# Four graph layers in one kernel: score rows by transposes, neighbours summed first, single VectorE steps, new orders

## What was changed

- Score rows: `tB` and `tE` were products of the transposed input with a weight that holds the score vector in every column. The score of a node is now one more column of the features (`h` has 130 columns instead of 129), and four transposes of that column, broadcast to 128 columns, make the row.
- Fourth stage: it multiplied by the weight first and then summed over neighbours; now it sums over neighbours first (`ax_D`), and one product with each weight follows (`out_D`).
- Stage A's rows are split into bf16 parts in a tile of half the width, with four transposes instead of eight, and the copy out of PSUM takes 32 partitions at a time.
- VectorE: steps that held several operations that depend on one another are split into steps of one operation each.
- `IN_BANK`, and the orders of the five engines' turns, are new. VectorE's delays are counted from 0 to 4 now, those of TensorE and ScalarE from 1 to 5.

```diff
@@ setup
-                for k, (wx, wt) in enumerate(((wx1, wt1), (wx3, wt3))):
+                for k, wx in enumerate((wx1, wx3)):
                     v.tensor_scalar(wx[:, P:P + 1], psF[:, 0, 2 * k * P:2 * k * P + 1], -(1.0 - SLOPE), None, ALU.mult)
-                    v.tensor_scalar(wt[:], psF[:, 0, (2 * k + 1) * P:(2 * k + 2) * P], -1.0, None, ALU.mult)
+                    v.tensor_scalar(wx[:, P + 1:P + 2], psF[:, 0, (2 * k + 1) * P:(2 * k + 1) * P + 1], -1.0, None, ALU.mult)
@@ TensorE
             def rows_A(g):
-                for k in range(2 * NT):
-                    last = nc.tensor.transpose(at("rowsA").bitcast(BF16)[:, k * P:(k + 1) * P], sp_tiles[k], identb[:])
+                for k in range(NT):
+                    last = nc.tensor.transpose(at("rowsA").bitcast(BF16)[:, k * P:(k + 1) * P], spA[:, k], identb[:])
...
                 def t_row(g):
-                    pe.wait_ge(s[f"xT{n}_ready"], g.now)
+                    pe.wait_ge(s[f"h012{n}_ready"], g.now)
+                    pe.wait_ge(s[f"h3{n}_ready"], g.now)
                     bank_free(g, "t" + n)
-                    mm(at("t" + n), wt[:], xT[:], start=True, stop=True).then_inc(s[f"t{n}_in_psum"], 1)
+                    for j in range(NT):
+                        last = nc.tensor.transpose(at("t" + n)[:, j * P:(j + 1) * P],
+                                                   att[n]["h"][:, j, P + 1:P + 2].to_broadcast([P, P]), ident[:])
+                    last.then_inc(s[f"t{n}_in_psum"], 1)
...
-            def h_D(g):
-                pe.wait_ge(s["xTD_ready"], g.now)
-                bank_free(g, "hD")
-                features("hD", xTD, l2w1[:]).then_inc(s["h1D_in_psum"], 1)
-
-            def agg_D(half):
+            def ax_D(half):
                 def step(g):
                     if half == 0:
-                        pe.wait_ge(s["h1D_ready"], g.now)
-                        pe.wait_ge(s["xTdD_ready"], g.now)
-                        bank_free(g, "aggD")
-                        mm(tiles(at("aggD")), onesb[:], bias_l2, start=True, stop=False, skip_group_check=True)
-                    for i in range(half * NT // 2, (half + 1) * NT // 2):
-                        dst = at("aggD")[:, i * P:(i + 1) * P]
-                        for j in range(NT):
-                            mm(dst, att2_j[:, j, i * P:(i + 1) * P], h1D[:, j], start=False, stop=False,
-                               skip_group_check=True)
-                        last = mm(dst, xTdD[:, i * P:(i + 1) * P], l2w0[:], start=False, stop=True, skip_group_check=True)
+                        pe.wait_ge(s["applied_C"], g.now)
+                        bank_free(g, "axD")
+                    for j in range(half * NT // 2, (half + 1) * NT // 2):
+                        last = mm(at("axD"), xD[:, j], att2_j[:, j], start=(j == 0), stop=(j == NT - 1))
                     if half == 1:
...
+            def out_D(g):
+                pe.wait_ge(s["axT_ready"], g.now)
+                pe.wait_ge(s["xTdD_ready"], g.now)
+                bank_free(g, "outD")
+                mm(tiles(at("outD")), onesb[:], bias_l2, start=True, stop=False, skip_group_check=True)
+                for i in range(NT):
+                    dst = at("outD")[:, i * P:(i + 1) * P]
+                    mm(dst, axT[:, i * P:(i + 1) * P], l2w1[:], start=False, stop=False, skip_group_check=True)
+                    last = mm(dst, xTdD[:, i * P:(i + 1) * P], l2w0[:], start=False, stop=True, skip_group_check=True)
+                last.then_inc(s["outD_ready"], 1)
@@ VectorE: one of the chains; centre_A1, variance_A, split_A, max_A, stats_B, gain_B, y_E and bn_* are split likewise
-            def y_C(g):
+            def q_C(g):
                 dve.wait_ge(s["x2C_in_psum"], g.now)
                 v.tensor_tensor(qC[:], tiles(at("x2")), hgat[:], ALU.add).then_inc(s["qC_ready"], 1)
+
+            def y_C(g):
                 dve.wait_ge(s["qC_ready"], g.now)
@@ ScalarE
-                a.copy(rowsA[:], at("rowsA").bitcast(BF16)).then_inc(s["rowsA_ready"], 1)
+                rows = at("rowsA").bitcast(BF16)
+                a.copy(rowsA[0:32, 0], rows[0:32, 0:N])
+                a.copy(rowsA[32:64, 1], rows[32:64, 0:N]).then_inc(s["rowsA_ready"], 1)
```

More of the change, by code:

```diff
@@ L123, in resnorm_gnn @@
         eps_c = sb("eps_c", [P, 1])
[L124 to L127, removed]
+        wx1 = sb("wx1", [P, P + 2])
+        wx3 = sb("wx3", [P, P + 2])
         bst = sb("bst", [P, 2])
[L130 to L136, removed]
+        biases = sb("biases", [P, 4 * P + 2])
+        hi = sb("hi", [P, 4 * P + 2], BF16)
+        mid = sb("mid", [P, 4 * P + 2], BF16)
+        lo = sb("lo", [P, 4 * P + 2], BF16)
+        brows = sb("brows", [P, 4 * P + 2], BF16)
+        bias_p = brows[:, 0:P + 2]
+        bias_1, bias_2, bias_l2 = (brows[:, P + 2 + k * P:P + 2 + (k + 1) * P].rearrange("p (a d) -> p a d", a=1)
                                    .to_broadcast([P, NT, P]) for k in range(3))
@@ L163, in resnorm_gnn @@
         rA, irA = rirA[:, 0:1], rirA[:, 1:2]
[L164 to L171, removed]
+        rowsA = sb("rowsA", [P, 2, N], BF16)
+        spA = sb("spA", [P, NT, P], BF16)
+        sp_parts = [spA[:].rearrange("p t (a b) -> p t a b", a=4)[:, :, 0:2, k] for k in range(3)]
         r1A = sb("r1A", [P, NT, 2])
@@ L209, in resnorm_gnn @@
         IN_BANK = [
-            [("rowsA", 1), ("tE", 5), ("sumA", 0), ("sqA", 0), ("x2", 3)],
[4 rows of a table removed]
-            [("xTE", 5), ("h012E", 5), ("aggD", 4), ("aggE", 5)],
-            [("pairA1", 1), ("h3B", 2), ("pE0", 5), ("pE3", 5)],
-            [("xTD", 4), ("tB", 2), ("pE1", 5)],
+            [("sumA", 1), ("sqA", 1), ("pairA2", 1), ("pB1", 2)],
+            [("aggA", 2), ("pairA0", 1), ("pE0", 5), ("aggE", 5)],
+            [("xTD", 4), ("h3B", 2), ("tB", 2)],
+            [("xTE", 5), ("h3E", 5), ("gin", 3), ("h012B", 2), ("pE2", 5), ("x2", 3)],
+            [("xTB", 2), ("pE1", 5), ("pB0", 2), ("aggB", 2)],
+            [("axD", 4), ("pairA1", 1), ("z", 3)],
+            [("rowsA", 1), ("pairA3", 1), ("outD", 4), ("zT", 3), ("pB2", 2)],
+            [("h012E", 5), ("tE", 5), ("pE3", 5), ("pB3", 2)],
         ]
@@ L240, in resnorm_gnn @@
         flat = lambda ap: ap.rearrange("p t j -> p (t j)")
-        rest1, rest2 = (flat(att[E]["p"][:])[:, k * (4 * P + 1):(k + 1) * (4 * P + 1)] for k in range(2))
+        rest1, rest2 = (flat(att[E]["p"][:])[:, k * (4 * P + 2):(k + 1) * (4 * P + 2)] for k in range(2))
         room = att[E]["pT"][:].rearrange("p t u d -> p (t u) d")
@@ L287, in _ @@
                     (biases[:, 0:P], on_all(bp)), (gg_row[:, 0], on_all(gat_g)), (gb_row[:, 0], on_all(gat_b)),
[L288 to L289 removed]
+                    (biases[:, P + 2:2 * P + 2], on_all(b1)), (mlp_gb[:, 0:1], column(mlp_g)), (mlp_gb[:, 1:2], column(mlp_b)),
+                    (biases[:, 2 * P + 2:3 * P + 2], on_all(b2)), (biases[:, 3 * P + 2:4 * P + 2], on_all(l2_bias)), (eps_c[:], on_all(eps)),
                     (elast[:], l2_e[0:1, EDGES - 1:EDGES].partition_broadcast(P)),
@@ L586, in diag_D @@
                 pool.wait_ge(s["xTD_ready"], g.now)
-                pool.wait_ge(s["aggD_ready"], g.last)
+                pool.wait_ge(s["outD_ready"], g.last)
                 pool.tensor_tensor(xTdD[:], xTD[:], diag2[:], ALU.mult).then_inc(s["xTdD_ready"], 1)
             def turn(t):
-                t.run(diag_D, 4)
-                t.run(rstd_B, 3)
-                t.run(rstd_Z, 3)
+                t.run(rstd_C, 3)
+                t.run(rstd_B, 2)
+                t.run(rstd_E, 5)
                 t.run(power_A, 0)
-                t.run(rstd_D, 4)
-                t.run(rstd_C, 3)
                 t.run(rstd_A, 1)
-                t.run(rstd_E, 5)
+                t.run(diag_D, 3)
+                t.run(rstd_Z, 2)
+                t.run(rstd_D, 3)
             turns(pool, turn)
@@ L671, in step @@
                     bank_free(g, f"pairA{j}")
-                    mm(at(f"pairA{j}"), rowsA[:, N + j * P:N + (j + 1) * P], rowsA[:, 0:N], start=True,
+                    mm(at(f"pairA{j}"), rowsA[:, 1, j * P:(j + 1) * P], rowsA[:, 0], start=True,
                        stop=True).then_inc(s[f"eA{j}"], 1)
@@ L818, in turn @@
+            def turn(t):
+                t.run(agg_A0, 2)
+                t.run(agg_A1, 2)
+                t.run(transpose_xE, 5)
+                t.run(transpose_xD, 4)
+                t.run(sum_A, 1)
+                t.run(h3_E, 5)
+                t.run(h012_E, 5)
+                t.run(squares_A, 1)
+                t.run(ax_D0, 4)
+                t.run(t_E, 5)
+                t.run(ax_D1, 4)
                 t.run(rows_A, 1)
-                t.run(pT_B3, 3)
-                t.run(agg_B1, 3)
+                t.run(gin0, 3)
@@ L835, in turn @@
+                t.run(z_C, 3)
                 t.run(h012_B, 2)
                 t.run(h3_B, 2)
[L837 to L843, removed]
                 t.run(pT_E1, 5)
-                t.run(agg_A1, 1)
```

(178 more changed lines are left out.)

129 lines of the change are left out of this document (48 added, 81 removed), and 5 rows, old and new, of tables (IN_BANK, READ_BY).

## The computation

```python
def layer0(x):            # stage A
    e = (x @ a_i)[:, :, None] + (x @ a_j)[:, None, :]
    e = (e - mean) * rsqrt(var + 1e-14) * adj + adj       # mean, var over each graph
    alpha = softmax(where(e >= 0, e, 0.2 * e), axis=1)
    return sigmoid(einsum('bij,bjd->bid', alpha, x))
def layer1(x):            # stages B (attention) and C with Z (the MLP)
    h = x @ Wp + bp
    s = leaky_relu((h @ a_src)[:, :, None] + (h @ a_dst)[:, None, :], 0.2)
    attn = softmax(where(adj <= 0, lowest, s), axis=-1)
    g = relu(layernorm(einsum('bmn,bnh->bmh', attn * adj, h)) * gat_g + gat_b)
    z = relu(layernorm(((1 + eps) * g + adj @ g) @ W1 + b1) * mlp_g + mlp_b)
    return relu(z @ W2 + b2 + g)
def layer2(x):            # stage D; A2 = softmax over the edges, the same for all graphs
    return (A2 * eye) @ (x @ W[0]) + (A2 * (1 - eye)) @ (x @ W[1]) + bias
def layer3(x):            # stage E
    h = x @ W
    e = leaky_relu((h @ a_src)[:, :, None] + (h @ a_dst)[:, None, :], 0.2)
    return elu(softmax(where(adj_loops == 0, -1e9, e), axis=-1) @ h)
for f in (layer0, layer1, layer2, layer3):
    x = layernorm(x + f(x))
```

## Baseline

| | |
|---|---|
| time, median of 3 executions | 1327.42 us (1327.37 to 1328.85) |
| profiled execution, its own time | 1329.5 us |
| its span in the trace | 1327.8 us |
| TensorE matmul (PE) busy | 1167.9 us, 88% |
| VectorE (DVE) busy | 1163.5 us, 88% |
| ScalarE (ACT) busy | 1017.9 us, 77% |
| GpSimd (POOL) busy | 408.1 us, 31% |

### Its profile

The page is one execution under the profiler, slowest core; times in us unless marked ns, Lnnn a source line. Parts: engine busy times, 40 slices in busy tenths (PEclk is TensorE's granted clock), DMA queues, the critical chain, the costliest instruction groups (busy, mean ns, idle before and its releaser), DMA issues. The chain is left out here.

```text
span 1327.8 us, 30557 instructions
## 1 busy us (share of the span) xinstructions
PE 1167.9 (88%) x8412; PEld 984.1 (74%) x8412; DVE 1163.5 (88%) x4200; ACT 1017.9 (77%) x2548; POOL 408.1 (31%) x831
## 2 busy tenths in 40 slices
PE   4637799999999999999999999999999999999873
PEld 3225578888787788788888777887888787788763
DVE  7737789999999999999999999999999999997643
ACT  1124578888888888888888888888888888888764
POOL 8001233323323333323232233333233322333220
PEclk9867899999999999999999999999999999999986
DMA  2000000110101001111001110011100011100000
GB/s 59 1 27 29 24 25 18 33 32 24 32 32 32 16 24 32 32 32 32 30 25 32 32 32 16 24 32 32 32 32 24 32 32 32 31 11 31 17 9 17
DMA packets 59462, 35.97 MB, mean 27 GB/s; under 512 B 3873, under 2 KB 54817, under 8 KB 59425
## 3 DMA queue, kind: packets, MB, share of 16 engines
q1 hardware_dynamic: 59424, 35.54, 8.8%
HBM read 18.75 MB, written 8.39 MB: 20 GB/s over the span
## 5 line engine op out<-in xcount | busy, mean ns | idle before, releaser
L564 POOL TENSOR_TENSOR lnve_Z<-lnmv_Z,consts 128x4 f32<-128x4 f32 x32 | 17.4, 543 | 468.2 <-DVE lnmv_Z L878 468.2
L685 PEld LDWEIGHTS ps<-xsA,pA 128*128 128x128 f32 x1024 | 123.9, 198 | 30.1 <-ACT xsA L1177 28.7
L685 PE MATMUL ps<-xsA,pA 128*128 128x128 f32 x1024 | 131.2, 284 | 10.4 <-ACT xsA L1177 10.4
L750 PE MATMUL ps<-hE,pTE 128*128 128x128 f32 x1024 | 139.5, 280 | 0.6 <-ACT pTE L1269 0.6
L750 PE MATMUL ps<-hB,pTB 128*128 128x128 f32 x1024 | 135.1, 275 | 0.7 <-DVE pTB L921 0.7
L808 PE MATMUL ps<-h1D,att_j 128*128 128x128 f32 x1024 | 135.2, 275 | 0.0
L765 PE MATMUL ps<-gin_j,hgat 128*128 128x512 f32 x256 | 120.6, 615 | 15.9 <-ACT hgat L1240 15.8
L750 PEld LDWEIGHTS ps<-hB,pTB 128*128 128x128 f32 x1024 | 129.3, 192 | 6.9 <-DVE pTB L921 0.9
L750 PEld LDWEIGHTS ps<-hE,pTE 128*128 128x128 f32 x1024 | 125.9, 194 | 3.0 <-issue 0.8
L808 PEld LDWEIGHTS ps<-h1D,att_j 128*128 128x128 f32 x1024 | 127.1, 192 | 1.4
L1167 ACT ACTIVATE pA<-vA,nmA,rirA 128x512 f32<-128x512 f32 x128 | 104.3, 815 | 29.2 <-DVE nmA L985 29.2
(11 more groups left out here) (230 smaller groups left out, 3126.0 us busy)
## 6 DMA issues: line engine op xcount, KB each, us to landing
xA<-in_x_dram SPq DMA_DIRECT2D x32, 256.0 KB, 3.0
xrA<-in_x_dram SPq DMA_DIRECT2D x32, 256.0 KB, 2.8
xrB<-xB SPq DMA_DIRECT2D x32, 256.0 KB, 2.3
out_dram<-xout SPq DMA_DIRECT2D x32, 256.0 KB, 2.2
adj_i<-in_adj_dram SPq DMA_DIRECT2D x1, 1024.0 KB, 5.4
a<-in_L_gnn_a_dram SPq DMA_DIRECT2D x2, 64.0 KB, 4.7
w_sb<-in_L_gnn_W_dram SPq DMA_DIRECT2D x2, 64.0 KB, 4.0
l2w<-in_L_gnn_W_dram SPq DMA_DIRECT2D x2, 64.0 KB, 3.4
```

Source lines behind the costliest of these rows:

```text
L685: last = mm(at("aggA")[:, i * P:(i + 1) * P], pA[:, j, i * P:(i + 1) * P], xsA[:, j], start=(j == 0), stop=(j == NT - 1))
L750: last = mm(at("agg" + n)[:, i * P:(i + 1) * P], att[n]["pT"][:, i, j], att[n]["h"][:, j, 0:P], start=(j == 0), stop=(j == NT - 1))
```

## On the chip

The kernel now needs 4.2% less time.

| | before | after |
|---|---|---|
| time, median | 1327.39 us (1327.03 to 1328.85) | 1271.13 us (1268.61 to 1273.95) |
| ratio | | 0.9575, 95% interval 0.9551 to 0.9598 |
| profiled execution, its own time / span | 1329.5 / 1327.8 us | 1268.6 / 1266.9 us |
| one turn in the middle of the loop | 36.57 us | 34.53 us |

A forecast was written before the change was run, and what follows sets the result against it. The prediction took TensorE and VectorE, both nearly full, to bound each of about 32 turns together. A turn 1.3 us shorter, 35.1 us, gave 42 us: 1,327 - 42 = 1,285 us, 8 in 10 between 1,253 and 1,318.

The forecast's parts named there:

- Only what shortens both lists of work shortens a turn: Main loop: TensorE (283.5 of 300 us busy) and VectorE (285.5) both full, so a turn shortens only if both lose work.
- TensorE loses 1.0 us per turn: TensorE's turn: two score rows save 0.84 us, four fewer bf16 transposes about 0.2 us, the fourth stage nothing in columns.
- VectorE loses 1.0 to 1.8 us per turn in gaps: VectorE's turn: no work lost, but gaps at y_C (0.20 us) and lnve_B (1.15 us) shrink; 1.0 to 1.8 us less.
- 32 turns of 1.3 us less, start and end unchanged: Whole loop: turn 35.1 us, 1.3 us shorter, over 32 turns 42 us; start and end keep their length.
- The way to a slower kernel: Score rows wait one ScalarE copy later for copied features: 0.5 us more per turn, 1,343 us; slower given 0.13.

## Review

### Why the prediction was right, and which of its steps missed

The time fell from 1,327 to 1,271 us where 1,285 was forecast, within the range of 1,253 to 1,318. The direction and the place, the length of a turn, were right. In what follows an engine's list is its part of a turn without the waits that the timeline marks. The main cause of the result is that VectorE's list became 2.28 us shorter per turn (35.80 to 33.52 us), in orders that keep VectorE's waits at 0.95 us. In the kernel before, the one after and three kernels that put the score rows, VectorE's chains, or both back into the changed kernel, the turn is VectorE's list plus 0.7 to 1.0 us.

Point by point:

- **"Only what shortens both lists of work shortens a turn", since TensorE and VectorE are about equally busy.** This step failed. Put VectorE's chains side by side again in the changed kernel, and the turn grows by 0.97 us with TensorE's list unchanged (33.00 and 33.07 us). Put the score rows back instead, and TensorE has 0.75 us more to do per turn, while the turn stays within 0.1 us (34.57 against 34.47): TensorE only waits less. VectorE sets the pace of the loop; TensorE, with 283.5 of 300 us busy against VectorE's 285.5, had looked no different. The waits hinted at it: 1.96 us per turn on TensorE, 0.72 on VectorE. TensorE still sets a floor under the turn: its old list of 34.55 us would not have fitted in the new turn of 34.47.
- **TensorE loses 1.0 us per turn: 0.84 us by score rows as transposes, 0.2 us in stage A's rows, nothing in the fourth stage.** It lost 1.55. The score rows were sized well (0.86 to about 0.44 us each). Four transposes fewer in stage A were worth more, 0.71 to 0.23 us by starts, part of which was an unmarked gap. The fourth stage stayed about the same. Most of this work was not where the turn came from.
- **VectorE loses 1.0 to 1.8 us per turn in gaps.** The mechanism was right and the size too small: 2.28 us. Two parts make up most of it. One is the chains. With their steps side by side again in the changed kernel, VectorE's list is 1.18 us longer and the kernel 27.5 us slower; with the score rows put back in both kernels of the pair, it is 1.50 us longer. Four `bn_stats` of 128x128 take 0.96 us to the start of the `bn_aggr` that needs them (607.20 to 608.16) and 0.78 us when another operation follows (632.04 to 632.82). The other is `lnve_B`, a small step of stage B's layer norm (128x4): 1.15 us before and 0.16 us after, because GpSimd's `xTdD`, an operation of the fourth stage, no longer runs at the same time. `xTdD` stretches a masking step of stage E on VectorE, `wE`, by 0.35 us instead. With score rows and chains both put back, only the orders and the smaller edits remain, and VectorE's list is still 0.73 us shorter than before and the kernel 15.8 us faster.
- **32 turns of 1.3 us less, start and end unchanged.** The 1.3 us did not follow from the step before it: if both lists had to shrink, TensorE's 1.0 us was the bound, 32 us in all. The turn fell by 2.04 us. In the profiled runs the 24 turns between the eighth and the last graph, counted by a VectorE step that comes once per turn (`lmA`), gave 48.9 us, the part ahead of them took 0.5 us more, and the end 12.6 us less (142.6 to 130.1 us from the last `lmA`): 61 us in all. So the first turns gained nothing as a whole, and the end did not keep its length; why it shrank was not traced. That 1,285 lay within 14 us of the time is partly luck: too small a gain per turn was counted over too many turns.
- **The way to a slower kernel: score rows wait for ScalarE's copy of the features.** That is real. In the old orders, with the few steps moved that they need, the score rows alone made the kernel slower, 1351 us or 1.5%, with a new TensorE wait of 1.21 us for that copy. In the new orders the same wait is 0.20 us.

The old orders did not give VectorE's saving back as time either: with its chains pulled apart there, its list was 1.88 us shorter and the turn only 0.22 us, 1326 us in all, for its waits rose by 1.67 us. That kernel also made TensorE wait 0.81 us for `xTdD`, so it does not show that no arrangement near the old one would do. The split of the 56 us in the new orders is 27.5 us for chains and 8.5 us for score rows, each put back alone and known to some 4 to 5 us by the intervals, 40.6 us for both, and 15.8 us for the rest. What the score rows are worth lies almost wholly outside the middle of the loop: with them put back, start and end together are 12.4 us longer in the profiled runs. How much of that is work and how much the clock is open, as the granted clock between 85 and 130 us was 0.61 there and 0.69 in the changed kernel. That the rest is mainly `lnve_B` rests on the traces alone: from the start of `lnve_B` to the next operation VectorE saves 0.9 us, `wE` gives 0.4 of it back, and that is 0.5 of the 0.73 us by which its list stays shorter. The orders of each engine, the fourth stage and stage A's rows were not run one by one.

The stretch of `lnve_B` is what the Trainium skill, page "SBUF — State Buffer", section "Who interferes with whom", leads one to look for: a VectorE instruction with two SBUF inputs and a GpSimd instruction that reads SBUF contend for a shared read interface, and the order of issue decides which of them blocks. The traces agree: 1.15 us beside `xTdD`, which had started 0.14 us earlier, and 0.16 us away from it, while `vA`, with one input in PSUM, took 0.69 us beside it. On operations in a row the Trainium skill, page "VectorE: DVE Perf Modes", section "The DRAIN you can't avoid", reports that eight `tensor_copy` took the same time with a semaphore after each as with one after the last. No run here repeats that test; where an operation waits for the one right before it, the order did count here: four `bn_stats` ahead of the operation that needs them took about 0.2 us more than ahead of another one.

### What to carry to other kernels

When two engines look equally busy in a pipelined loop, split each one's turn into its list and its waits: the engine with fewer waits is the first suspect, as work saved on the other can turn into waiting. The split alone does not decide it: with the score rows put back here, TensorE waited less than VectorE (0.81 against 0.99 us) and the turn stayed the same. Giving one engine its old work back, the rest unchanged, does. On VectorE, look for dependent small operations that stand side by side, and for tiny operations with durations far above their size, and look at GpSimd's timeline beside them. In this kernel a shorter list was worth its time only where the fixed orders of the other engines let the loop close earlier (in the old orders VectorE's list lost 1.88 us and the turn 0.22), so re-order the turn together with the edit, and measure each part by putting it back.

### What the runs showed of the hardware

- Four f32 transposes of 128 columns take 0.44 us on TensorE at a granted clock of 1.00, half of one f32 product of 512 columns (0.86 us), though they write as many columns; the source may be one column, broadcast.
- A VectorE operation on 128x4 took 1.15 us beside a GpSimd operation that read two SBUF tiles, and 0.16 us away from it; a 128x512 one takes 0.68 us. The moved GpSimd operation cost another VectorE operation with two SBUF inputs 0.35 us. It also goes the other way: in the old kernel with its chains apart, the GpSimd operation started 0.05 us after a VectorE operation that reads SBUF twice and took 1.76 us instead of 1.27.
- A dependent VectorE operation right behind its source starts 0.1 to 0.2 us later than an independent one: 0.96 against 0.78 us behind four `bn_stats`, 0.19 against 0.08 us behind `lmA` on 128x4 (start to start). With ten such links put back per turn the kernel lost 27.5 us, the largest single part of the gain.
